# The order of a macaron block's instructions as written strings of letters

**Profiler page.** How to read it: one execution, slowest core, us unless ns; L and a number is a source line. 1 busy time by engine, 2 the same in 40 slices (tenths; PEclk the granted TensorE clock), 3 DMA queues, 4 the chain that set the end, 5 groups by cost and what they waited for, 6 DMA issues and landing times.

```text
span 974.1 us, 15892 instructions
## 1 busy us (share of the span) xinstructions
PE 918.0 (94%) x6214; PEld 392.7 (40%) x6214; DVE 614.4 (63%) x993; ACT 479.1 (49%) x656; POOL 280.4 (29%) x382
## 2 busy tenths in 40 slices
PE   4999999999989998889999898999999998999998
PEld 3556545444425444224534222243432221445444
DVE  7993446657777787777787767668775650252231
ACT  3651441243174331876332598843229999632340
POOL 4766361342044320123330011124101001252240
PEclk9999999999999999999999999999989999999999
DMA  7000140060000500000140000000000000000000
GB/s 267 1 1 1 44 65 1 2 109 1 1 2 2 102 8 1 2 1 2 44 66 1 23 2 2 1 1 1 1 22 2 1 2 1 2 1 1 22 1 22
DMA packets 19770, 20.22 MB, mean 21 GB/s; under 512 B 3057, under 2 KB 18417, under 8 KB 19697
## 3 DMA queue, kind: packets, MB, share of 16 engines
q1 hardware_dynamic: 18048, 17.76, 8.3%
q10 hardware_dynamic: 1648, 1.44, 0.5%
HBM read 12.78 MB, written 6.29 MB: 20 GB/s over the span
## 4 chain that ended last, share of the span: by engine, by line
PE 80%; ACT 7%; DVE 7%; issue 5%; DMA 0%; ACTq 0%; POOL 0%; DVEq 0%; POOLq 0%
PE ps L1159 13%; PE ps L1161 12%; PE ps L1160 12%; PE ps L1188 11%; PE ps L1354 9%; PE ps L1307 7%; PE ps L1189 5%; ACT inter L791 5%; PE ps L1335 5%; DVE sg L1099 2%; DVE sg L1096 2%; PE ps L1146 1%; PE ps L1262 1%; PE ps L1270 1%; PE ps L1278 1%
## 5 line engine op out<-in xcount | busy, mean ns | idle before, releaser
L791 ACT ACTIVATE inter<-ps 128x1024 f32<-128x1024 f32 (+3 forms) x320 | 266.3, 898 | 136.4 <-PE ps L1335 134.9
L1099 DVE TENSOR_REDUCE sg<-ps 128x2 f32<-128x1024 f32 (+3 forms) x222 | 226.8, 1042 | 51.1 <-PE ps L1307 31.6
L801 ACT ACTIVATE wreg<-ps,gelu_in 128x512 f32<-128x512 f32 x112 | 77.1, 688 | 259.1 <-PE ps L1161 259.1
L682 POOL TENSOR_TENSOR inter<-wreg,inter 128x512 f16<-128x512 f32 x112 | 129.3, 1157 | 233.5 <-ACT inter L771 233.4
L968 DVE SCALAR_TENSOR_TENSOR wreg<-ps,kappa,wreg 128x512 f32<-128x512 f32 x128 | 95.7, 747 | 132.8 <-PE ps L1161 129.2
L1188 PE MATMUL ps<-wd,inter 128*128 128x512 f16 x512 | 171.0, 380 | 0.0
L1354 PE MATMUL ps<-inter,v 128*17 128x512 f32 (+3 forms) x1280 | 151.9, 546 | 6.3 <-issue 4.0
L675 POOL TENSOR_SCALAR_AFFINE_SELECT inter<-inter 128x256 f32<-128x256 f32 x128 | 51.4, 408 | 362.3 <-ACT inter L791 360.9
L1096 DVE TENSOR_REDUCE sg<-ps 128x1 f32<-128x512 f32 (+3 forms) x196 | 114.1, 627 | 54.5 <-PE ps L1307 37.3
L1189 PE MATMUL ps<-wd,inter 128*128 128x256 f16 x512 | 139.6, 273 | 0.0
L1307 PE MATMUL ps<-kreg,qreg 48*128 48x512 f16 (+3 forms) x640 | 109.3, 354 | 19.3 <-DVE sg L1099 7.7
(11 more groups left out here) (131 smaller groups left out, 845.5 us busy)
## 6 DMA issues: line engine op xcount, KB each, us to landing
qk_split<-oT SPq DMA_DIRECT2D x4, 1024.0 KB, 4.1
kreg<-qk_split SPq DMA_DIRECT2D x24, 128.0 KB, 4.4
qreg<-qk_split SPq DMA_DIRECT2D x24, 128.0 KB, 7.1
out_x<-xres SPq DMA_DIRECT2D x4, 512.0 KB, 3.0
xres<-in_L_attn_x SPq DMA_DIRECT2D x3, 512.0 KB, 8.8
kreg<-in_L_ffn_gate_W_packed SPq DMA_DIRECT2D x4, 256.0 KB, 6.3
kreg<-in_L_ffn_up_W_packed ACTq DMA_DIRECT2D x4, 256.0 KB, 7.3
kreg<-in_L_ffn_down_W_packed SPq DMA_DIRECT2D x1, 1024.0 KB, 10.1
```

What stands on the lines that cost most here:

```text
L682: pool.tensor_tensor(inter[:, 1, u, :], prod_ring[:, u % 3, :], inter[:, 0, u, :], ALU.subtract).then_inc(s_inter, 1)
L791: act.activation(p_slot(pair)[:, :, 0:w // P, :], ps[:, 512 * b:512 * b + 1024].rearrange("p (a k q) -> p a k q", a=2, q=P)[:, :, 0:w // P ...
L1099: dve.tensor_reduce(m_part[:, r, part, col:col + 9:8], both[:, :, 0:width], AX.X, ALU.max).then_inc(s_slot_read, 1)
```

**Starting point.**

- time, median of 3: 975.6 us (974.34 to 976.14)
- profiled execution, time: 975.82 us
- its span: 974.1 us
- TensorE busy: 918.0 us (94%)
- VectorE busy: 614.4 us (63%)
- ScalarE busy: 479.1 us (49%)
- GpSimd busy: 280.4 us (29%)
- both-bank reductions of max units (L1099): 222, mean 1042 ns
- weighted values (L1354), 1280 matmuls: 151.9 us busy
- mean granted clock of TensorE: 0.993

**Task.**

```python
def block(x, ...):                    # x: 1 x 2048 x 256, f32
    x = x + 0.5 * ffn(layernorm(x))
    x = x + attn(layernorm(x))
    x = x + 0.5 * ffn(layernorm(x))   # the same weights as in the first
    return x

def ffn(x):                           # weights: 4-bit codes with a scale for each 32
    gate, up = x @ Wg.T, x @ Wu.T     # 256 -> 2048
    return (gelu_tanh(gate) * up) @ Wd.T

def attn(x):                          # 16 heads of 16
    q, k, v = split(x @ w_project.T)
    att = softmax(causal(q @ k.T / 4))
    return (att @ v) @ w_out.T
```

**Modification.** The estimate of times and the rules that placed units by it are gone. Instead each stretch has a string. Each letter takes the next unit of its own queue: f a gate, up or down unit, s scores, p weighted values, m a max unit or the two small units that close a group of them (negate, rows), c the output projection's chain, n statistics, t transpose, q and v the projections. The order inside each queue and the banks that a unit gets are as before. What the engines compute is not changed; only the list `order` is. The first feed-forward (chunk 0) is not touched.

The letters m number 24 and 44 in feed-forward 1 and 2, 21 in attention 0, 40 in feed-forward 3, 43 in attention 1, 40 in feed-forward 4, 57 in attention 2, 40 in feed-forward 5 and 43 in attention 3: 352, of which 320 are max units and 32 the closing ones. Without the closing ones the four attentions hold 19, 39, 53 and 39 max units, 150 in all, and the feed-forwards 170.

```diff
+        PLAN = (
+            "nffffftfffqqfffvnfffffffffffffffmmfmmfmmffmmmfftffmfmmffmmfmmffmmffmfmfmmfffmmf",
+            ("nfmmffffmmmftfmfmmfqqfvffmmfffmmffmmffmfffmfnmmfffmmfmmffmmfmmffmtfffmmffmfmmmfffmmfmmfmsmfm"
+             "mffsmmfmfs"),
+            "mssmsmspsmssmpmsspspmmmsspsmspmssmpmpssmpmsspmssmssmppssmpsmspsmp",
...
+            ("sspsmspmsspsmmmspsmspsmsmspmsspsmpssmpmsspsmssmppmsspmssmpsmspsmsmsmpssmpsmspsmspsmspmsspssm"
+             "sssmpsmppsmspsmsmspsmspsmsmspsmmspspmsmspspsmspsmspsmspspmssmpmsmsmspsmspsmspsmspsmspsmspmss"
+             "mpsmspsmspsmp"),
...
+            "ffffffffffffffffffffffffffffffffffffffffffffffff",
+        )
         def the_order():
             order = []
-            pe, act, dve, pool = 0.0, 0.0, 0.0, 0.0
...
+            queues = {"s": iter(scores), "p": iter(values), "m": iter(maxima), "c": iter(chain),
...
+            for (stretch, k), plan in zip(MAIN, PLAN):
+                turn, ring = 0, 0
...
+                for letter in plan:
+                    kind, n, u = next(queues[letter])
+                    at = None
+                    if kind in SLOTTED and stretch == "ffn":
+                        at, turn = ((4, 5), (6, 7))[turn], 1 - turn
+                    elif kind in SLOTTED:
+                        at = tuple(5 + (ring + a) % 3 for a in range(2 if kind == "max" else 1))
+                        ring += len(at)
+                    order.append((kind, n, u, at))
             return order
```

More of the change, by code:

```diff
@@ L221, in max_units @@
                     for q in range(TPC) for part in range(c + 1) for hp in range(2)]
+        PLAN = (
[3 more added lines that the diff above has]
+            "mssmsmspsmssmpmsspspmmmsspsmspmssmpmpssmpmsspmssmssmppssmpsmspsmp",
+            ("fpnfccfcfmmffcfccfccfcfccfmmfctfmfqqnfvfffmmffmmfmmffmmfmmffmffmmffmmffmmtffmfmmffmmfmfmmfmm"
+             "ffmsfmmfmmsffmmfmf"),
+            ("smssmpsmspsmspmspmsspsmsspssmmmssmppmsspmspmssmpsmsmspmsspsmspsmsmssmpsmpsmspsmpsmspsmpsmsps"
+             "mssmsspmssmppmsmspsmmspsmspsmpmsspmssmmssppm"),
+            ("fpnfmmffccfcfccfccfcfccfcfctfffqqnfvffmmfmmffmmffmmffmmffmmffmmmfffmmfmtffmfmfmmfmmfmfmmfmfm"
+             "mffmmffmsmfmsmffmsm"),
+            ("sspsmspmsspsmmmspsmspsmsmspmsspsmpssmpmsspsmssmppmsspmssmpsmspsmsmsmpssmpsmspsmspsmspmsspssm"
+             "sssmpsmppsmspsmsmspsmspsmsmspsmmspspmsmspspsmspsmspsmspspmssmpmsmsmspsmspsmspsmspsmspsmspmss"
+             "mpsmspsmspsmp"),
+            ("fpfmmffcfccfccfmffmmfccfcfmmffccfcffmmffmmffmmmfcfffmmfmmnffffmmffmtfmffmmfmmffmmfmfmfmsmfmm"
+             "ffmmsffmmffsmm"),
+            ("sspsmsmspsmspsmspsmspmsspmsspsmmmspsmspsmspsmspspsspssmssmspsmppmsspspsmspsmspsmspsmspsmsmsp"
+             "smsmspsmspsmspsmspssmspsspssmspsmppsmspspsmspssmspsmspsmspsmspsmspsmspsmspsmmspssmpsspsssssp"
+             "ppsspsspsspsspsspsspsspsssspsspsspsspspsspspssp"),
+            "fpfffcfffcffccfffffffccfcfcfcffccfffcnfffffffftffffffffffffffff",
+            "ffffffffffffffffffffffffffffffffffffffffffffffff",
+        )
@@ L223, in the_order @@
         def the_order():
             order = []
-            pe, act, dve, pool = 0.0, 0.0, 0.0, 0.0
[L230 to L237, removed]
-            for n in range(NGRP):
-                todo += [("max", n, u) for u in max_units(n // NG, n % NG)] + [("negate", n, None), ("rows", n, None)]
@@ L240, in the_order @@
[L240 to L366, removed]
-                        if lead and pairs < lead and max(bank_end[0], bank_end[1], end.get(("in", steps[pairs // 2][0]), 1e9)) <= pe - 0.3 \
-                                and m >= 2:
-                            scores()
-                        fill_ffn()
@@ L372, in scores @@
-            def scores():
-                nonlocal act, pairs
-                t, hp = pairs // 2, pairs % 2
-                _, c, _, j = steps[t]
-                w, b = CT - max(0, P * (j - TPC * c)), pair_bank[pairs]
-                run("rows", 0.03 + w / 2400, max(bank_end[b], bank_end[b + 1]))
-                act = bank_end[b] = bank_end[b + 1] = max(act, pe + LAG) + 0.18 + 2 * w / 1207
-                exp_end.append(act + 0.55 * (j >= TPC * c))
-                order.append(("scores", t, hp, None))
-                pairs += 1
@@ L383, in pv @@
-            def pv():
-                nonlocal pe, act, pv_next, pv_in_bank
-                n, c, g, j = steps[pv_next]
-                w, last = CT - max(0, P * (j - TPC * c)), j == TPC * (c + 1) - 1
-                ready = max(exp_end[2 * pv_next + 1], max(pv_in_bank, bank_end[4]) if j == 0 else 0.0)
-                run("columns", 0.03 + 4 * w / 2400, ready)
-                order.append(("pv", pv_next, last, None))
-                if last:
-                    act = end["copy", n] = pv_in_bank = max(act, pe + LAG) + 0.62
-                pv_next += 1
@@ L394, in pace @@
-            def pace(now, place_now):
-                rest, due, room = 0, 0.0, 0
-                left = {}
-                for kind, n, _ in todo:
-                    left[n] = left.get(n, 0) + (kind == "max")
-                for n in range(now + 1, NGRP):
-                    rest += left.get(n, 0)
-                    pairs = 2 * (first_step[n] - place_now[0]) - place_now[1] - 1
-                    guests = sum(FFN_UNITS for k, (kind, c) in enumerate(MAIN)
-                                 if kind == "ffn" and MAIN.index(("attention", now // NG)) < k <
-                                 MAIN.index(("attention", n // NG)))
-                    due = max(due, rest / max(1, pairs + guests))
-                return due
@@ L409, in fill_attention @@
-            def fill_attention(until, credit):
-                while todo:
-                    item = todo[-1]
-                    start, late = start_of(item), 0.9 if credit >= 1 else 0.0
-                    if item[0] == "negate" or start <= pe + max(0.05, late) and \
-                            max(start, pe) + cost_of(item) <= until + late:
-                        credit -= item[0] == "max"
-                        put(todo.pop())
-                    else:
-                        break
-                return credit
@@ L421, in attention @@
-            def attention(c):
-                nonlocal pe, act, solo, ring
-                solo, ring = False, 0
-                credit = 0.0
-                for n in range(NG * c, NG * c + NG):
-                    while ("in", n) not in end:
-                        put(todo.pop())
-                    if pairs == 2 * first_step[n]:
-                        pe = max(pe, end["in", n])
-                    last_step = first_step[n] + TPC * (c + 1)
-                    while pairs < 2 * last_step:
-                        t, hp = pairs // 2, pairs % 2
-                        if pairs == first_pairs[c] + EARLY:
-                            pv()
-                        scores()
-                        if hp == 0 and pv_next < t - 1:
-                            pv()
-                        credit = fill_attention(bank_end[pair_bank[pairs] if pairs < len(pair_bank) else 0],
-                                                credit + pace(n, (t, hp)))
-                while pv_next < last_step - 1:
-                    pv()
-                for kind, q in (("o", 0), ("o", 1), ("split", 0), ("o", 2), ("split", 1), ("project", 0), ("o", 3),
-                                ("split", 2), ("project", 1), ("split", 3), ("project", 2), ("project", 3)):
-                    chain.append((kind, TPC * c + q, None))
-                chain.reverse()
@@ L447, in the_order @@
-            for kind, k in MAIN:
-                (ffn if kind == "ffn" else attention)(k)
+            scores, values, maxima, chain = [], [], [], []
+            for t in range(len(steps)):
+                scores += [("scores", t, 0), ("scores", t, 1)]
+                values.append(("pv", t, steps[t][3] == TPC * (steps[t][1] + 1) - 1))
+            for n in range(NGRP):
+                maxima += [("max", n, u) for u in max_units(n // NG, n % NG)] + [("negate", n, None), ("rows", n, None)]
@@ new lines, in the_order @@
+            for c in range(NCH):
+                chain += [(kind, TPC * c + q, None) for kind, q in
+                          (("o", 0), ("o", 1), ("split", 0), ("o", 2), ("split", 1), ("project", 0), ("o", 3),
+                           ("split", 2), ("project", 1), ("split", 3), ("project", 2), ("project", 3))]
+            jobs = range(2, len(JOBS))
+            queues = {"s": iter(scores), "p": iter(values), "m": iter(maxima), "c": iter(chain),
+                      "n": iter([("statistics", k, None) for k in jobs]), "t": iter([("transpose", k, None) for k in jobs]),
+                      "q": iter([("qk", c, a) for c in range(NCH) for a in range(2)]),
+                      "v": iter([("v", c, None) for c in range(NCH)])}
@@ new lines, in the_order @@
+            for (stretch, k), plan in zip(MAIN, PLAN):
+                turn, ring = 0, 0
```

(5 more changed lines are left out.)

**Outcome.** Run time went down by 3.2%.

The changed kernel takes 943.36 us (median of 4 runs, 942.91 to 943.94) where the kernel before, run beside it, takes 974.97 us: a ratio of 0.9678, 95% interval 0.966 to 0.9696. That is 31.6 us less. 12 us were forecast.

The account below looks back on a forecast made before the run. Behind chunk 0, TensorE was taken to bound the feed-forwards, the exponentials and bank exchange the attentions. Feed-forwards 20 us less and attentions 8 us more left 12 us of gain: 963.5 us, range 949 to 978.

Parts of the forecast that it names:

- The count of moved units: Attentions: 98 max units there before by one-bank reductions, 150 after, so 52 leave the feed-forwards.
- the term of 20 us: Feed-forwards: 52 max units fewer at 0.38 us each make them 20 us shorter.
- the prediction's 0.38 us: Feed-forwards: TensorE time taken for one max unit, 0.34 us held plus the mask and the change of operation.
- The term of 8 us for the attentions: Four attentions together: they grow by 8 us, from more max units, tighter VectorE and ScalarE waiting longer for scores.
- The 10 us in which TensorE stood idle in attention 1: Attention 1: scattered idle time of 10 us, against about 6 us of TensorE wanted by some 17 more max units.
- a max unit's own price on TensorE: One max unit holds TensorE for 0.34 us, taken as 0.38 us with the mask and the change of operation.
- the units in sum are the same: Whole kernel: the change adds and removes no work, it only moves max units.
- VectorE did not become the pace: Attention 1: VectorE gets tighter, 39 max units wanting 44 of 56 us, but sets the pace only in the slower case.
- The way to the other side: Attention 0 to 2: VectorE's reductions set the pace, attentions grow some 27 us, 983 us; chance of slower 0.19.

Follow-up runs that it names:

- the 14 kernels in the table: The kernel before, the changed kernel, repeats of both, and versions with other orders of units in feed-forwards, attentions or both; 943.36 to 985.63 us.

**Why the prediction was wrong.**

The direction was right, the size was not: 12 us less were forecast, 963.5 us with a range of 949 to 978, and 943.4 us were measured, 31.6 us less. The sum was 20 us less in the feed-forwards, because 52 max units were to leave them, and 8 us more in the attentions. (A max unit computes scores on TensorE in two banks of PSUM, and VectorE reduces them to row maxima.) The main cause of the gain is that TensorE stands and switches less, in both kinds of stretch, with nearly the same units in each. Of 32.8 us behind the first feed-forward, between two profiled executions, 18.2 us are fewer waits, mostly of max units for VectorE, 8.3 us are 86 fewer changes of TensorE's tiling (590 to 504), and 6.0 us are stretches of half clock that are gone.

- **The count of moved units failed.** The prediction took it that a max unit in an attention always has two one-bank reductions, found 98 such units before, and so had 52 leave the feed-forwards. The description of the kernel before says this too, and it is not so: the units go round banks 5, 6 and 7, and every third has banks 6 and 7, which the program reads with one both-bank reduction there too. In the attentions of before 55 such reductions stand beside 195 one-bank ones. Written as strings, the kernel before has 147 max units in its attentions and the changed one 150. One more row would have shown it: the both-bank line in the same windows.
- **So the term of 20 us was empty.** Three units more in the attentions, at the prediction's 0.38 us, are 1.1 us. The feed-forwards 1 to 5 did get 11.5 us shorter (439.5 to 428.0 us), by another mechanism: max units stand in pairs, so the tiling changes less often, and they wait less. With their new orders alone, and the attentions as before, they took 428.0 us too. With 39 pairs split again in the changed kernel they took 437.7 us, for 70 changes more; at 0.096 us each these are 6.7 of the 9.7 us.
- **The term of 8 us for the attentions had the wrong sign.** They were to grow, and fell by 21.3 us (302.8 to 281.5 us). The 10 us in which TensorE stood idle in attention 1 were read as scattered room for more units. They were part of the loss itself: TensorE starts its matmuls in the order of the list, so a max unit whose banks VectorE has not read holds back the scores that ScalarE needs for its exponentials. Max units stood 17.5 us for VectorE before and stand 4.8 us; in attention 1 they stood 6.6 us and stand 1.4 us, and ScalarE waited 18.5 us for scores and waits 9.9 us. Which feature of the new order does this is known in part only: scores put ahead of 48 max units in the order of before brought 3.6 us.
- **The borders were not looked at.** In the kernel before an attention begins with a unit that weights the values and writes a bank which VectorE still has to read; TensorE stood 2 us for it at two borders. With that unit put first again in the changed kernel the time rose by 8.8 us (952.2 us), of which 5.3 us are waits. The new orders of the attentions alone brought 8.6 us and those of the feed-forwards alone 15.5 us, 24 of 31.6 us; 6.6 us of what the attentions lost came only with both.
- **The clock was not in the sum.** The profile of before showed 0.94, 0.97 and 0.97 of the granted clock in attention 0, 1 and 3, worth 6.0 us; two profiles of the changed kernel lost nothing there. Part of it is chance: over 33 runs the kernel before took 976.0 to 977.6 us at a mean clock of 0.991 (13 of them) and 972.3 us at 0.998 (two). At 0.998 for both, the changed kernel is 28 to 29 us faster. Which stop sets the half clock off is open.
- **What held:** a max unit's own price on TensorE (0.34 us before, 0.33 us after), that the units in sum are the same, and that VectorE did not become the pace. The way to the other side, TensorE standing behind a full set of banks, is real but was met by another edit: with max letters moved together in the feed-forwards of before so that three stood in a row in 12 places, the kernel took 985.6 us.

**What to carry to other kernels.**

On an engine that takes its work in order, first ask of its idle time which instruction stands there and what stands behind it; only then take it as room. Count units by what the program does in each place (here the banks decide which instruction reads them), not by one line of the profile. Where two kinds of work meet, let the new stretch begin with what feeds the pacing engine, and group work of one tiling only as far as the buffers reach: two in a row gained here, three in a row stood.

**What the runs showed of the hardware.**

A change of tiling costs TensorE about 0.096 us here: with this price for each change, what is left of the 14 kernels in the table is the same within 1.4 us, though the changes run from 502 to 591. From the timeline of the changed kernel, where 128-row matmuls meet max units (48 rows, two at a time):

```profile
688.31 0.27 PE L1021 MATMUL ps<-wd,inter 128*128 128x256 f16 x1
688.42 0.38 PE L1020 MATMUL ps<-wd,inter 128*128 128x512 f16 x1
688.63 0.27 PE L1021 MATMUL ps<-wd,inter 128*128 128x256 f16 x1
688.84 0.55 PE L1139 MATMUL ps<-kreg,qreg 48*128 48x512 f16 x4
```

A 256-column matmul is followed by one of the same tiling after 0.11 us (688.31 to 688.42) and by the max unit after 0.21 us (688.63 to 688.84). The Trainium skill, TensorEngine Tiling (Array Packing), Key Properties, says that changing the tiling mode, not just the tile, drains TensorE. The trace agrees that the change takes time, 0.10 us in these rows; that a drain is what takes it, no row shows.

Half clock came inside attentions in which TensorE was mostly busy. TensorE alone in the kernel before, ten us ahead of a drop and the drop itself, twice:

```profile
393.30:403.30 10.00, 8.64 (x93) 1.00 0.01 2
403.30:406.70 3.40, 3.40 (x18) 0.51 0.00 0
714.20:724.20 10.00, 8.05 (x59) 1.00 0.06 20
724.20:731.00 6.80, 6.53 (x30) 0.50 0.15 51
```

It was busy 8.64 and 8.05 of 10 us, with a stop of 1.95 us just ahead of the second drop, and then got 1.2 instead of 2.4 GHz. The Trainium skill, TensorE: Matmul & The Clock Gate, Part 1, has these two levels and says that activity releases the throttle. The trace agrees: it has these two levels alone, and in both drops TensorE was busy nearly throughout, 3.40 of 3.40 and 6.53 of 6.80 us, before the full clock came back.
